# A vision transformer tower on one core: the 63 identity products between TensorE's stages are left out

### What is the reference?

```python
h = tok(x)                      # patches of 768, layernorm, 768 -> 192, layernorm
h = h + attn(_layernorm(h))     # 12 heads, content + shifted position scores, softmax, Wo, layernorm
h = h + ffn(_layernorm(h))

# ffn: first half of the images ("large")
x = x + attention(ln(x))                     # 12 heads, w_qkv, w_proj
x = x + gelu(ln(x) @ w_fc1 + b) @ w_fc2 + b  # 192 -> 768 -> 192
# second half ("small"): the gumbel-weighted sum over three widths (192, 96, 64 channels kept), each with its own weight
```

### What was edited?

The function `stay_busy` and all its 22 calls, 63 products in all, are left out. Every other instruction and its order stay.

```diff
-            def stay_busy(w, bank, count):
-
-                for i in range(count):
-                    pe.matmul(ps[w][:, bank, 0:P], wtok[:, 0, 0:P], wtok[:, 0, 0:P], start=True, stop=True)
-
...
             first_embed(1)
-            stay_busy(0, C, 4)
             positions()
-            stay_busy(0, C, 3)
             position_weights()
...
             front_scores(0, 0)
-            stay_busy(0, D3, 5)
             front_scores(0, 1)
-            stay_busy(0, D3, 2)
             values(0, 0)
...
             embed_part(2, 1, 2)
-            stay_busy(0, D3, 7)
             transposes(0, 0, 0)
-            stay_busy(0, D3, 1)
             transposes(0, 1, 0)
...
             front_scores(1, 0)
-            stay_busy(0, D3, 5)
             front_scores(1, 1)
-            stay_busy(0, D3, 1)
             embed_part(3, 0, 0)
...
             attend(1, 1, 0)
             fc1(0, 0)
-            stay_busy(1, D3, 5)
             project_first(1, 1)
...
             front_queries(3, 0, C)
-            stay_busy(1, C, 4)
             content_scores(2, 1)
...
             fc2(2, 2)
-            stay_busy(0, C, 3)
             mlp_turn(3, 1)
-            stay_busy(0, C, 3)
             fc1(3, 0)
```

More of the change, by code:

```diff
@@ L1752, in _ @@
             second_scores(0, 0)
-            stay_busy(0, D3, 3)
             second_scores(0, 1)
@@ L1772, in _ @@
             front_queries(2, 1, C)
-            stay_busy(1, D3, 4)
             front_scores(2, 0)
             transposes(1, 0, 0)
-            stay_busy(0, D3, 2)
             input_sum(1, 0)
@@ L1872, in _ @@
             transposes(3, 1, 0)
-            stay_busy(0, C, 1)
             attend(3, 0, 0)
@@ L1902, in _ @@
             transposes(3, 1, 1)
-            stay_busy(1, D3, 2)
             project_second(3, 0)
```

### What does the profiler show before the change?

How to read it: one execution, slowest core, us unless ns; L and a number is a source line. 1 busy time by engine, 2 the same in 40 slices (tenths; PEclk the granted TensorE clock), 3 DMA queues, 4 the chain that set the end, 5 groups by cost and what they waited for, 6 DMA issues and landing times.

```text
span 211.4 us, 6601 instructions
## 1 busy us (share of the span) xinstructions
PE 192.7 (91%) x2742; PEld 163.7 (77%) x2742; DVE 130.4 (62%) x300; ACT 101.4 (48%) x223; POOL 92.8 (44%) x189
## 2 busy tenths in 40 slices
PE   0999989938999899899989999999998999989994
PEld 0999769926778678678866977977788888879893
DVE  1287130486983779995549878766759874774301
ACT  6201441359635552574646475457763524652230
POOL 4036000689999986038994012692011076401300
PEclk9999999996999999999999999999999999999999
DMA  5898088994456000145000004610000000100101
GB/s 210 300 242 272 22 282 215 305 301 188 130 198 171 3 3 3 63 170 141 0 3 3 0 3 180 194 40 3 3 0 3 3 2 0 40 3 0 37 3 37
DMA packets 8512, 19.96 MB, mean 94 GB/s; under 512 B 1649, under 2 KB 3586, under 8 KB 8482
## 3 DMA queue, kind: packets, MB, share of 16 engines
q1 hardware_dynamic: 7794, 19.16, 28.4%
q10 hardware_dynamic: 688, 0.38, 0.6%
HBM read 14.81 MB, written 4.72 MB: 92 GB/s over the span
## 4 chain that ended last, share of the span: by engine, by line
PE 36%; DVE 8%; POOL 3%; issue 2%; ACT 1%; DVEq 0%; POOLq 0%
PE ps L1629 10%; PE ps L1611 8%; PE ps L1412 3%; PE ps L1545 3%; PE ps L1393 2%; DVE inv L1104 2%; PE ps L1558 2%; PE ps L1398 1%; DVE top L1051 1%; PE ps L1379 1%; PE ps L1514 1%; POOL h L462 1%; PE ps L1405 1%; PE ps L1364 1%; PE ps L1572 1%
## 5 line engine op out<-in xcount | busy, mean ns | idle before, releaser
L438 POOL TENSOR_TENSOR var_eps<-mv,norm_eps 128x1 f32<-128x1 f32 x34 | 7.4, 218 | 59.2 <-DVE mv L998 59.1
L793 ACT ACTIVATE hid<-ps,col 128x196 f32<-128x196 f32 x48 | 17.8, 423 | 25.8 <-PE ps L1611 25.7
L1611 PE MATMUL ps<-n2T,w 96*128 96x196 f32 (+2 forms) x120 | 25.4, 341 | 0.3 <-ACT n2T L694 0.3
L1104 DVE RECIPROCAL inv<-ps 96x196 f32<-96x196 f32 x16 | 22.0, 1372 | 4.8 <-PE ps L1398 4.6
L1611 PEld LDWEIGHTS ps<-n2T,w 96*128 96x128 f32 (+2 forms) x120 | 19.2, 186 | 3.4 <-issue 2.1
L439 POOL TENSOR_TENSOR rstd<-var_eps,minus_half 128x1 f32<-128x1 f32 x34 | 19.5, 572 | 2.7
L1629 PE MATMUL ps<-w_kept,hid 128*113 128x64 f32 (+2 forms) x144 | 20.3, 287 | 0.0
L1629 PEld LDWEIGHTS ps<-w_kept,hid 128*113 128x113 f32 x144 | 18.3, 178 | 1.3 <-issue 0.7
L687 ACT ACTIVATE prob<-sc 128x588 f32<-128x588 f32 x16 | 11.3, 705 | 16.0 <-DVE sc L1056 9.6
L1638 PE MATMUL ps<-wtok 128*128 128x128 f32 x126 | 18.6, 282 | 0.0
L1638 PEld LDWEIGHTS ps<-wtok 128*128 128x128 f32 x126 | 16.0, 191 | 2.4 <-issue 2.1
(11 more groups left out here) (139 smaller groups left out, 418.5 us busy)
## 6 DMA issues: line engine op xcount, KB each, us to landing
raw_scores<-raw SPq DMA_DIRECT2D x8, 480.0 KB, 2.9
posS<-raw_scores SPq DMA_DIRECT2D x32, 116.1 KB, 2.9
xt<-x_dram SPq DMA_DIRECT2D x8, 384.0 KB, 7.4
xT_even<-x_t_dram SPq DMA_DIRECT2D x4, 384.0 KB, 6.8
xT_odd<-x_t_dram SPq DMA_DIRECT2D x4, 384.0 KB, 11.8
w<-w_fc_dram SPq DMA_DIRECT2D x2, 576.0 KB, 10.9
out_dram<-res SPq DMA_DIRECT2D x8, 96.0 KB, 1.7
wtok<-w_tok_dram SPq DMA_DIRECT2D x1, 576.0 KB, 4.0
```

The lines of the kernel that those rows point to most:

```text
L793: last = act.activation(blocks(hid_all[:, j, i, :]), ps[w][:, bank, i * BOTH:(i + 1) * BOTH].rearrange("p (x t) -> p x t", t=TOK), ACT.Gel ...
L1104: link(dve.reciprocal(inv[w][:], ps[w][0:DC, B, 4 * TOK:8 * TOK]))
L1611: last = pe.matmul(dst, w1[a:b, kc, cols], blocks(n2T_all[a:b, kc, :]), start=(opened and k == 0 and not (small and i > 0)), stop=(k == le ...
```

### How fast was the old version?

| | before |
|---|---|
| time, median of 3 | 213.36 us |
| profiled execution: time / span | 213.15 / 211.4 us |
| mean granted TensorE clock | 0.992 |
| TensorE matmul busy | 192.7 us (91%) |
| VectorE / ScalarE / GpSimd busy | 130.4 / 101.4 / 92.8 us |
| `stay_busy` matmuls (L1638), records and busy | 126, 18.6 us |
| chain that ended last, share of PE / DVE / POOL | 36% / 8% / 3% |

### Faster or slower?

Slower: a run takes 3.2% more time than it did.

The changed kernel takes 220.99 us, the median of 4 runs (218.94 to 226.79), against 213.25 us before: a ratio of 1.0325 with a 95% interval of 1.0278 to 1.0372. Timed a second time, beside the experiments, it took 219.83 us (218.46 to 222.69) against 213.22 us, 1.0294 (1.0255 to 1.0333). An execution over 1.5% above the fastest of its kernel counts as slow here, and the ratios leave such executions out while the medians hold all of them. The change makes the kernel slower by 3%, more than forecast. Its time is spread more widely than that of the kernel before, and in the two executions of it that were traced the clock falls at different places.

What follows compares the result with a forecast made beforehand. The prediction took the kernel as close to TensorE-bound after 12 us, with most products filling waits: 213.4 us less 1.15 and 1.5 us of gain, plus 5 us for clock falls, gives 215.8 us, between 210 and 222 us.

Steps and rivals of the forecast that it cites:

- what bounds: After its first 12 us the kernel is close to bound by TensorE, but most products fill waits for softmax or an eviction.
- the sign: Slower: 215.8 us against 213.4 us, with a chance of 0.51 for slower by over 1%.
- the gain: Time saved by leaving out products: 1.15 us on the late chain of waits and about 1.5 us before 100 us.
- the price of a fall: Each new clock fall behind a thin stretch costs about 1.7 us of full speed work, two thirds of it on the path.
- the sum: Whole-kernel forecast: 213.4 - 1.15 - 1.5 + 5 = 215.8 us.
- The count: Four or five new clock falls, in stretches made thin such as the windows at 57, 81 and 198 us.
- the five late products that stand on the chain of waits: On the chain reaching back to 103.7 us, these products hold 0.91 + 0.24 = 1.15 us, counted as gain.
- the products ahead of 100 us: Some 50 of 63 products; of their 11.4 us about 1.5 us is true gain, the rest turns into waiting.
- one share of all falls: Two thirds of 7.5 us lost speed (5 us) on the path, since matmuls and softmax alternate with little slack.

### Why was the prediction wrong?

**Right: what bounds, and the sign.** The prediction said that the products mostly fill waits, that leaving them out makes thin stretches (windows in which TensorE has little to do), that the granted clock falls behind these, and that this outweighs the gain. Falls of TensorE's clock in the middle of the kernel are the main cause of the measured outcome, and this is shown. Without the products the kernel took 219.8 to 221.0 us against 213.2 us, at mean clocks of 0.886 to 0.945 against 0.98 to 0.99. With the 26 products between 52 and 95 us put back alone it took 211.72 us (0.9944 of the kernel before, 0.9924 to 0.9964), with the 24 early ones put back alone 222.56 us. In the traced execution of the changed kernel, with a span 6.6 us longer, two falls in that middle stretch cost 2.9 and 2.6 us, and one ahead of the last MLP 1.7 us.

**Wrong: the price of a fall.** The step that failed first is "four or five new falls of about 1.7 us, 7.5 us of lost speed, two thirds of it (5 us) on the path". It took its size from the one fall in the profile of the kernel before, 3 us at a clock of 0.59 and 3 us at 0.84. That was the smallest size there is in these traces: of 32 further executions of that kernel, 16 lost 1.7 us and the other 16 lost 3.4 to 3.8 us. In the traced execution of the changed kernel three falls lost 3.4 us each and one 1.7 us, 10.3 us more in all than in the profile of the kernel before, and in the longest execution 23.9 us more. Of the 3.4 us of each middle fall 2.6 to 2.9 us, about four fifths, was on the path, after whatever leaving out the products around it gave back; each cost two and a half times the 1.1 us that the sum gave it. What sets how long a fall lasts was not found. In the longest execution the clock stayed at 0.50 from 105 to 117 us, with TensorE shown busy all the time. The count was nearer: three new falls in the one traced execution, four in the other.

**Wrong: the gain.** The sum took off 1.15 us for the five late products that stand on the chain of waits, and 1.5 us for the products ahead of 100 us. With the 13 late products alone left out the kernel took 213.20 us (1.0005, 0.9972 to 1.0037). Eight of them stood in waits and gave nothing. The five on the chain gave 0.5 us in the trace and not 1.15 us, because without the four at 121 us the next matmul waited 0.53 us for VectorE: a piece on the chain is worth only the time until the next wait ends. A fall ahead of the last MLP takes back 1.7 us in some executions. With the 24 early ones alone left out it took 212.78 us (0.9981, 0.9959 to 1.0002). With both groups left out and the middle kept it took 211.72 us, so they hold 1.4 us together, where the sum had 2.65 us for all 63. What the middle products cost by themselves cannot be told apart from the falls that they prevent.

Put together for the traced execution: the sum had +5 us for the falls and -2.65 us for the gain, 2.4 us in all. Measured were +7.2 us for the three falls on the path, -0.1 us up to 60 us and -0.5 us between 94 and 200 us, 6.6 us in all. The two terms missed by about as much, both to the same side.

**Missed: where a fall costs nothing.** The prediction put one share of all falls on the path. Ahead of 48 us none of it is there, because the softmax waits for its position scores, and TensorE for the softmax: with the middle products alone in place the clock stood at 0.50 to 0.53 from 27 to 36 us, and the second set of turned probabilities still started at 46.59 us, against 48.13 us in the kernel before. And what a busy row means was not asked. With each product cut to one partition the engine was as long occupied (1.38 us for ten records in both), and the clock fell to 0.50 behind windows that show 3.00 us busy in 3 us; that kernel took 224.76 us, no better than without the products.

The Trainium skill, "TensorE: Matmul & The Clock Gate", Part 1, says that the array's clock is gated to half or full rate by a monitor of how busy the engine has been. The traces agree on the two levels: whole 3 us windows stand at 0.50 or 1.00, and 49x196 matmuls in groups of eight took 1.57 or 0.88 us. They do not agree with "busy" read as occupied: with the products cut to one partition, windows of 3.00 us busy were followed by 0.50. The measurement decides. The same part also says that the monitor's observation runs freely and is not reset by the kernel's start, and that how many matmuls run at the low clock when a kernel warms up therefore varies from run to run. That fits what happened here in mid-kernel: in two executions of the changed kernel the last MLP group started behind the same waits of 0.86 and 0.96 us, and took 4.57 us in one and 2.89 us in the other.

### What carries over to other kernels?

Products that only keep TensorE at work paid where its speed sets the pace behind a thin stretch: here 26 of 63 carried the whole effect, and those ahead of a wait for another engine could go. The last few, ahead of the last MLP, guarded against a fall of 1.7 us that comes in some executions only. Price a fall of the clock from several executions and by the slack of the matmuls behind it, and not by the mildest fall in sight: here falls lost 1.7 us, 3.4 us or more. Price a piece on the chain of waits by when the next wait would end, not by its length. Test filler by the granted clock behind it: products that occupied the engine as long but used one partition did nothing here.

### What did the runs show of the hardware that was not expected?

A float32 product of 128 columns over one partition took as long as one over 128 partitions (median 270 and 275 ns a record) but did not hold the clock: 0.901 to 0.937 in the mean, against 0.98 to 0.99 for the full products. TensorE can be shown busy for 12 us on end at a clock of 0.50 (105 to 117 us of the longest execution) without the clock rising. And the same program falls at other places from one execution to the next: eight executions of the changed kernel ranged from 0.886 to 0.945 in mean clock and from 216.7 to 225.0 us in span, and a window of about 1.2 us busy at 57 us was followed by 1.00 in one trace of it and by 0.52 in that of the kernel with only the early products.
